# Another order of the units of a transformer kernel's loop and of its last two batches

### What is the reference?

```python
x = x + tanh(g_xattn[0]) * L0_xattn(layernorm(x), ctx, ctx)   # retention-like, A summed over the batches
x = x + tanh(g_ffn[0])   * L0_ffn(layernorm(x))               # relu MLP + softmax-weighted expert
x = x + tanh(g_xattn[1]) * L1_xattn(layernorm(x), ctx, ctx)   # 8 heads of 32 rows, softmax over 512
x = x + tanh(g_ffn[1])   * L1_ffn(layernorm(x))               # shared MLP + routed experts

# L1_xattn
qk = einsum('bdm,bdn->bmn', qh, kh) * scale
ret = einsum('bmn,bcn->bcm', softmax(qk, axis=-1), vh)
# L1_ffn
scores = sigmoid(x_flat @ w_gate)
_, topk_idx = top_k(scores, 6)
pos = position of each (token, k) in its expert's list; valid = pos < 256
x_disp[e, pos] = x_flat[token]
up = x_disp @ w_up; out_r = (silu(g) * v) @ w_down
routed = sum_k w[k] * out_r[e_k, pos_k]
```

### Which lines change?

ORDER is another permutation of the same kinds of units, some with another lag; a lag of one more means that the unit treats a batch one step later. STEPS goes from 6 to 7, so ENDING, which is written anew, begins one step later. F.upA of batch 0 now stands ahead of F.logits, so it takes over the wait for the weights.

```diff
--- before.py
+++ after.py
@@ -431,34 +431,28 @@
 
 
 ORDER = [(u.split("+")[0], int(u.split("+")[1])) for u in """
-F.out0+0 T.sum1a+2 T.Q7+2 F.stats+0 F.out1+0 T.V4+2 T.sum1b+2 T.S0+1 T.V5+2 F.norm+0 T.cT+1 T.S1+1 F.gateA+0 T.sum1c+2 F.turnA+0 T.S2+1
-T.A1+2 T.add0+2 R.send1+3 T.V6+2 T.V7+2 T.Z1+2 F.turnB+0 F.gateB+0 T.S3+1 T.P0+1 T.add1+2 R.acc+2 R.x0+3 R.stats+2 F.x1a+0 T.S4+1 R.x1+3
-T.M0+1 R.norm+2 F.x1b+0 T.Q0+1 R.turnA+2 F.stats2+0 R.turnB+2 R.keep+2 F.next+0 R.x2+3 T.Q1+1 T.sum0a+1 R.gates+2 F.turn2A+0 F.norm2+0
-R.send2+3 R.send3+3 F.turn2B+0 T.S5+1 R.x3+3 T.V0+1 F.logits+0 T.V1+1 F.best+0 T.S6+1 F.upA+0 R.sigmoid+2 T.S7+1 T.P1+1 F.upB+0 R.hot+2
-T.Q2+1 F.weight+0 T.M1+1 F.expert0+0 F.keys+0 T.Q3+1 F.expert1+0 R.pos+2 R.slots+2 R.places+2 T.Q4+1 T.sum0b+1 T.sum0c+1 F.down0+0 T.Q5+1
-F.down1+0 T.V2+1 R.send0+2 T.Q6+1 F.stats3+0 F.norm3+0 T.A0+1 T.Z0+1 T.V3+1
+F.out0+0 T.Q7+2 F.stats+0 F.out1+0 T.S0+1 T.V4+2 F.norm+0 T.V5+2 T.V6+2 T.cT+1 T.sum1c+2 T.S1+1 T.V7+2 R.send0+3 T.A1+2 F.turnA+0 F.turnB+0
+T.Z1+2 T.add1+2 R.send1+3 T.S2+1 R.x0+3 R.stats+2 F.gateA+0 F.gateB+0 T.S3+1 R.send2+3 R.x1+3 T.P0+1 R.norm+2 F.x1a+0 T.S4+1 T.M0+1 F.x1b+0
+F.stats2+0 F.norm2+0 R.turnA+2 R.turnB+2 R.x2+3 T.Q0+1 R.gates+2 T.Q1+1 T.V0+1 F.turn2A+0 F.turn2B+0 T.S5+1 T.sum0a+1 R.keep+3 R.send3+3
+R.x3+3 F.upA+0 T.S6+1 F.upB+0 R.sigmoid+2 T.S7+1 F.logits+0 F.best+0 F.weight+0 T.P1+1 F.expert0+0 R.hot+2 T.Q2+1 F.down0+0 T.sum0b+1
+R.acc+2 T.sum0c+1 T.Q3+1 T.M1+1 F.expert1+0 R.pos+2 T.Q4+1 R.slots+2 F.down1+0 T.V1+1 F.stats3+0 T.sum1a+1 R.places+2 T.Q5+1 F.norm3+0
+F.next+0 T.sum1b+1 T.V2+1 F.keys+0 T.A0+1 T.Z0+1 T.Q6+1 T.V3+1 T.add0+1
 """.split()]
-STEPS = 6
+STEPS = 7
 ENDING = [(u.split("/")[0], int(u.split("/")[1])) for u in """
-F.out0/6 T.sum1a/4 T.Q7/4 F.stats/6 F.out1/6 T.V4/4 T.sum1b/4 T.S0/5 T.V5/4 F.norm/6 T.cT/5 T.S1/5 F.gateA/6 T.sum1c/4 F.turnA/6 T.S2/5
-T.A1/4 T.add0/4 R.send1/3 T.V6/4 T.V7/4 T.Z1/4 F.turnB/6 F.gateB/6 T.S3/5 T.P0/5 T.add1/4 R.acc/4 R.x0/3 R.stats/4 F.x1a/6 T.S4/5 R.x1/3
-T.M0/5 R.norm/4 F.x1b/6 T.Q0/5 R.turnA/4 F.stats2/6 R.turnB/4 R.keep/4 F.next/6 R.x2/3 T.Q1/5 T.sum0a/5 R.gates/4 F.turn2A/6 F.norm2/6
-R.send2/3 R.send3/3 F.turn2B/6 T.S5/5 R.x3/3 T.V0/5 F.logits/6 T.V1/5 F.best/6 T.S6/5 F.upA/6 R.sigmoid/4 T.S7/5 T.P1/5 F.upB/6 R.hot/4
-T.Q2/5 F.weight/6 T.M1/5 F.expert0/6 F.keys/6 T.Q3/5 F.expert1/6 R.pos/4 R.slots/4 R.places/4 T.Q4/5 T.sum0b/5 T.sum0c/5 F.down0/6 T.Q5/5
-F.down1/6 T.V2/5 R.send0/4 T.Q6/5 F.stats3/6 F.norm3/6 T.A0/5 T.Z0/5 T.V3/5 F.out0/7 T.sum1a/5 T.Q7/5 F.stats/7 F.out1/7 T.V4/5 T.sum1b/5
-T.S0/6 T.V5/5 F.norm/7 T.cT/6 T.S1/6 F.gateA/7 T.sum1c/5 F.turnA/7 T.S2/6 T.A1/5 T.add0/5 R.send1/4 T.V6/5 T.V7/5 T.Z1/5 F.turnB/7 F.gateB/7
-T.S3/6 T.P0/6 T.add1/5 R.acc/5 R.x0/4 R.stats/5 F.x1a/7 T.S4/6 R.x1/4 T.M0/6 R.norm/5 F.x1b/7 T.Q0/6 R.turnA/5 F.stats2/7 R.turnB/5 R.keep/5
-F.next/7 R.x2/4 T.Q1/6 T.sum0a/6 R.gates/5 F.turn2A/7 F.norm2/7 R.send2/4 R.send3/4 F.turn2B/7 T.S5/6 R.x3/4 T.V0/6 F.logits/7 T.V1/6
-F.best/7 T.S6/6 F.upA/7 R.sigmoid/5 T.S7/6 T.P1/6 F.upB/7 R.hot/5 T.Q2/6 F.weight/7 T.M1/6 F.expert0/7 F.keys/7 T.Q3/6 F.expert1/7 R.pos/5
-R.slots/5 R.places/5 T.Q4/6 T.sum0b/6 T.sum0c/6 F.down0/7 T.Q5/6 F.down1/7 T.V2/6 R.send0/5 T.Q6/6 F.stats3/7 F.norm3/7 T.A0/6 T.Z0/6 T.V3/6
-T.sum1a/6 T.Q7/6 T.V4/6 T.sum1b/6 L.S0a/7 L.S0b/7 T.V5/6 T.cT/7 L.S1a/7 L.S1b/7 T.sum1c/6 L.S2a/7 L.S2b/7 T.A1/6 T.add0/6 R.send1/5 T.V6/6
-T.V7/6 T.Z1/6 L.S3a/7 L.S3b/7 L.P0/7 T.add1/6 R.acc/6 R.x0/5 R.stats/6 L.S4a/7 L.S4b/7 R.x1/5 L.M0/7 R.norm/6 L.Q0a/7 L.Q0b/7 R.turnA/6
-R.turnB/6 R.keep/6 R.x2/5 L.Q1a/7 L.Q1b/7 R.gates/6 R.send2/5 R.send3/5 L.S5a/7 L.S5b/7 R.x3/5 L.V0/7 L.V1/7 L.S6a/7 L.S6b/7 R.sigmoid/6
-L.S7a/7 L.S7b/7 L.P1/7 R.hot/6 L.Q2a/7 L.Q2b/7 L.M1/7 L.Q3a/7 L.Q3b/7 R.pos/6 R.slots/6 R.places/6 R.x0/6 R.x1/6 R.x2/6 R.x3/6 L.Q4a/7
-L.Q4b/7 L.Q5a/7 L.Q5b/7 L.V2/7 L.Q6a/7 L.Q6b/7 L.A0/7 L.V3/7 L.Q7a/7 L.Q7b/7 L.V4/7 L.V5/7 L.A1/7 L.add0/7 L.V6/7 L.V7/7 L.up0/7 L.up1/7
-L.add1/7 L.stats0/7 L.stats1/7 R.send0/6 R.send1/6 R.send2/6 R.send3/6 L.norm0/7 L.norm1/7 L.turn0/7 L.turn1/7 L.gates0/7 L.gates1/7
-L.sigmoid0/7 L.sigmoid1/7 L.hot0/7 L.hot1/7 L.pos0/7 L.pos1/7 L.up2/7 L.up3/7 L.up4/7 L.up5/7 L.up6/7 L.up7/7 L.slots0/7 L.slots1/7
-L.places0/7 L.places1/7 L.rows0/7 L.rows1/7
+F.out0/7 F.stats/7 T.Q7/5 F.out1/7 T.V4/5 T.S0/6 T.V5/5 F.norm/7 T.V6/5 T.sum1c/5 T.V7/5 T.S1/6 F.turnA/7 T.A1/5 F.turnB/7 T.Z1/5 T.add1/5
+T.S2/6 R.stats/5 F.gateA/7 R.keep/4 R.send0/4 F.gateB/7 T.S3/6 R.norm/5 F.x1a/7 T.S4/6 F.x1b/7 F.stats2/7 F.norm2/7 R.send1/4 R.send2/4
+R.turnA/5 T.P0/6 T.S5/6 R.turnB/5 R.gates/5 F.turn2A/7 F.turn2B/7 T.M0/6 F.logits/7 F.best/7 T.S6/6 F.upA/7 T.cT/6 T.S7/6 F.weight/7
+F.next/7 R.acc/5 F.expert0/7 R.sigmoid/5 T.Q0/6 F.upB/7 R.hot/5 T.Q1/6 T.P1/6 F.expert1/7 R.x0/4 T.Q2/6 T.V0/6 R.pos/5 T.M1/6 T.sum0a/6
+R.slots/5 T.V1/6 T.sum0b/6 T.Q3/6 F.down0/7 R.keep/5 T.Q4/6 F.down1/7 R.send3/4 T.sum0c/6 T.Q5/6 F.stats3/7 F.norm3/7 R.x1/4 T.V2/6 T.V3/6
+T.Q6/6 T.V4/6 T.Z0/6 T.Q7/6 T.sum1a/6 T.sum1b/6 T.V5/6 T.sum1c/6 F.keys/7 T.V6/6 T.add0/6 R.x2/4 T.A0/6 L.S0a/7 L.S0b/7 L.S1a/7 T.cT/7
+R.keep/6 L.S1b/7 R.acc/6 L.S2a/7 L.S2b/7 L.S3a/7 L.S3b/7 L.P0/7 T.V7/6 L.S4a/7 L.S4b/7 L.M0/7 T.Z1/6 L.Q0a/7 T.A1/6 R.places/5 L.Q0b/7
+T.add1/6 L.Q1a/7 L.Q1b/7 R.x3/4 L.Q2a/7 R.stats/6 L.Q2b/7 L.S5a/7 R.norm/6 R.x0/5 L.S5b/7 L.S6a/7 R.turnA/6 R.send0/5 R.send1/5 R.x1/5
+R.x2/5 R.turnB/6 L.S6b/7 R.gates/6 L.S7a/7 R.send2/5 L.S7b/7 L.P1/7 R.sigmoid/6 R.x3/5 L.V0/7 R.hot/6 L.Q3a/7 L.add0/7 R.send3/5 L.A0/7
+L.V1/7 R.slots/6 R.places/6 L.stats0/7 R.x0/6 R.x1/6 L.Q3b/7 L.M1/7 L.V2/7 L.norm0/7 L.V3/7 L.A1/7 L.Q4a/7 L.Q4b/7 R.pos/6 L.Q5a/7 L.add1/7
+L.Q5b/7 L.V4/7 L.Q6a/7 L.sigmoid0/7 L.stats1/7 L.hot0/7 L.norm1/7 L.Q6b/7 R.x2/6 L.slots0/7 L.V5/7 R.x3/6 L.places0/7 L.Q7a/7 L.sigmoid1/7
+L.rows0/7 L.hot1/7 L.Q7b/7 L.V6/7 L.rows1/7 L.V7/7 L.up0/7 L.up1/7 L.turn0/7 L.gates0/7 L.pos0/7 R.send0/6 L.turn1/7 R.send1/6 R.send2/6
+L.slots1/7 R.send3/6 L.gates1/7 L.pos1/7 L.up2/7 L.up3/7 L.up4/7 L.up5/7 L.up6/7 L.up7/7 L.places1/7
 """.split()]
 
 NW = 3
@@ -1280,6 +1274,8 @@
         def f_up(half):
             def stage(b):
                 pe.wait_ge(W["x2T_ok"], 2 * b + 2)
+                if b == 0:
+                    pe.wait_ge(v["ffn_in"], 16 * 4)
                 by_features(open_bank(f"F.up{'AB'[half]}", b), wupT, normT, half).then_inc(W["up_mm"], 1)
             return stage
 
```

### What does the profiler show before the change?

The page is one execution under the profiler, slowest core; times in us unless marked ns, Lnnn a source line. Parts: engine busy times, 40 slices in busy tenths (PEclk is TensorE's granted clock), DMA queues, the critical chain, the costliest instruction groups (busy, mean ns, idle before and its releaser), DMA issues.

```text
span 1148.1 us, 16391 instructions
## 1 busy us (share of the span) xinstructions
PE 1054.9 (92%) x6110; PEld 578.1 (50%) x6110; DVE 667.7 (58%) x1215; ACT 319.0 (28%) x446; POOL 580.5 (51%) x565
## 2 busy tenths in 40 slices
PE   6987989999999999999999997888999999999587
PEld 5975545454554454554545532247555555555232
DVE  2332363668778878687787785644334433443366
ACT  2411013223224133322232242320233333333121
POOL 1000005524877777787768778367455445545100
PEclk9988999999999999999999997698899999999799
DMA  5893049479473490581501306523899999984798
GB/s 181 297 385 142 0 145 407 171 268 384 176 273 120 151 335 11 201 294 42 206 29 47 120 19 237 185 110 130 302 362 331 375 351 343 368 316 165 302 420 341
DMA packets 93051, 259.60 MB, mean 226 GB/s; under 512 B 13727, under 2 KB 14111, under 8 KB 92208
## 3 DMA queue, kind: packets, MB, share of 16 engines
q1 hardware_dynamic: 40112, 145.26, 34.6%
q10 hardware_dynamic: 31872, 62.92, 14.4%
q0 software_dynamic: 20992, 50.42, 11.7%
HBM read 128.93 MB, written 138.00 MB: 232 GB/s over the span
## 4 chain that ended last, share of the span: by engine, by line
PE 80%; DMA 7%; DVE 6%; issue 2%; POOL 2%; ACT 2%; SPq 1%; POOLq 0%; ACTq 0%; DVEq 0%
PE banks L1215 18%; PE banks L1223 11%; PE banks L1726 10%; PE banks L1737 6%; PE banks L1712 6%; DMA e_eo<-y_d 5%; PE banks L1308 5%; PE banks L1378 5%; PE banks L1396 4%; PE banks L1237 3%; PE banks L1335 2%; DVE t_nmx L1005 1%; PE banks L1209 1%; PE banks L399 1%; ACT t_probs L807 1%
## 5 line engine op out<-in xcount | busy, mean ns | idle before, releaser
L1596 POOL DMA_INDIRECT y_d<-e_eo,e_ids x128 | 124.8, 975 | 130.2 <-DVE e_eo L1665 98.4
L704 POOL TENSOR_TENSOR t_psum<-t_psum,t_probs 128x512 f32<-128x512 f32 x112 | 141.1, 1291 | 33.2 <-ACT t_probs L807 31.9
L1005 DVE TENSOR_REDUCE t_nmx<-banks 128x4 f32<-128x2048 f32 x56 | 128.1, 2287 | 40.7 <-PE banks L1308 40.7
L807 ACT ACTIVATE t_probs<-banks 128x2048 f32<-128x2048 f32 x56 | 105.2, 1878 | 148.2 <-PE banks L1381 148.2
L716 POOL DMA_INDIRECT xs_d<-r_norm,r_xaddr x96 | 96.0, 1000 | 42.3 <-issue 26.6
L747 POOL DMA_INDIRECT ids_d<-r_tokk,r_addr x84 | 82.9, 987 | 49.0 <-DVEq L1158 26.9
L676 POOL TENSOR_TENSOR f_rstd<-f_veps,mhalf 128x2 f32<-128x2 f32 x24 | 17.0, 707 | 148.5 <-DVE f_veps L906 148.5
L1712 PE MATMUL banks<-ident,e_xg 128*128 128x128 f32 x512 | 72.2, 285 | 4.4 <-DMA e_xg<-xs_d 4.3
L1308 PE MATMUL banks<-b_key,b_qry 32*128 32x512 f32 x448 | 64.0, 641 | 13.1 <-DVE t_nmx L1005 11.2
L704 POOL TENSOR_TENSOR t_psum<-t_probs,t_probs 128x512 f32<-128x512 f32 x56 | 71.9, 1319 | 7.0 <-ACT t_probs L807 6.5
L1378 PE MATMUL banks<-b_qry,b_key 32*128 32x512 f32 x448 | 63.9, 640 | 8.4 <-ACT t_probs L807 8.4
(11 more groups left out here) (225 smaller groups left out, 1757.6 us busy)
## 6 DMA issues: line engine op xcount, KB each, us to landing
xs_d<-zero ACTq DMA_DIRECT2D x32, 1024.0 KB, 8.4
e_xg<-xs_d SPq DMA_DIRECT2D x32, 1024.0 KB, 10.1
y_d<-zero ACTq DMA_DIRECT2D x24, 1024.0 KB
e_xg<-y_d SPq DMA_DIRECT2D x16, 768.0 KB, 14.3
e_eo<-y_d SPq DMA_DIRECT2D x16, 768.0 KB, 14.7
wo<-in_wud SPq DMA_DIRECT2D x8, 768.0 KB, 6.0
wupT<-in_wud SPq DMA_DIRECT2D x8, 768.0 KB, 6.6
wdnT<-in_wud SPq DMA_DIRECT2D x8, 768.0 KB, 7.5
```

What stands on the lines that cost most here:

```text
L704: ins = g_.tensor_tensor(psum0[:, q, :], first[:, q, :], probs[s % NP][:, q, :], ALU.add)
L807: A(probs[s % NP][:, :, :], quad[:, :, :], ACT.Exp, scale=SCALE1).then_inc(W["exp_ok"], 1)
L1005: V.tensor_reduce(nmx[g][:, m, :], quad[:, :, :], axis=AX.X, op=ALU.max, negate=True).then_inc(W["mx_ok"], 1)
L1596: g_.indirect_dma_start(out=y_d, out_offset=bass.IndirectOffsetOnAxis(ap=ids[:, HC * p + n:HC * p + n + 1], axis=0), in_=eo[u][:, n, :], i ...
```

### What were the times without the change?

| | us |
|---|---|
| median of 3 runs | 1153.51 (1152.86 to 1154.8) |
| the profiled execution, its time | 1149.99 |
| the profiled execution, its span | 1148.1 |
| TensorE (PE) busy | 1054.9 (92%) |
| VectorE (DVE) busy | 667.7 (58%) |
| GpSimd (POOL) busy | 580.5 (51%) |
| ScalarE (ACT) busy | 319.0 (28%) |

### What was predicted before the run?

TensorE was taken to bound the kernel. Loop 0, first step +1, experts' start +1 and row stall +3.5 gave +5.5 us, rounded down to +4: 1157.5 us, 8 times in 10 between 1145 and 1170.

### What happened to the run time?

The kernel now needs 1.5% more time.

The kernel after takes 1171.58 us (median of 9 runs), beside 1153.06 us for the kernel before in the same comparison: 1.0152 times as long, with a 95% interval of 1.0127 to 1.0178, or 17.5 us at the ratio. The profiled execution took 1171.94 us, with a span of 1170.2 us, and the mean granted clock was 0.952.

The account below looks back on a forecast made before the run.

Parts of the forecast that it names:

- The loop costs nothing: Steady steps, 200 to 690 us: shorter waits for maxima (8.5 us before) and longer ones for exponentials (6.4 us) sum to zero.
- A wait costs what it lasts: Whole sum: added waits enter once at their length, such as 3.5 us for rows, without lower clock behind them.
- The first step costs 1 us: First step: gate products no longer fill the wait for the norm, +1 us.
- The way from the last attention product to the experts costs 1 us: Last batch's end: last x rows leave about 5 us earlier, but TensorE reaches L.up2 later; experts start about 1 us later.
- A stall of 3.5 us for the rows of pair 4: Experts' start: loads behind 12 moved scatters (15 us) issue 10 us later, land near 833; TensorE stalls about 3.5 us.
- The order of the last batches may save some waits: Last batches: possible saved waits, the reason for rounding the sum of +5.5 us down to +4.
- The strongest way to the other side: 700 to 750 us: denser TensorE keeps its clock up, worth up to 16 us, ending near 1143 us; faster: 0.34.

### Why was the prediction wrong?

The main cause of the outcome is the new order of the loop's units, whose waits the trace shows at the border of two steps; next to it stands a load that waits behind another one at the experts' start. With the order of before in the first six steps and the new ending kept, the kernel took 1161.6 us, 9.0 us less by the ratios (1.0152 to 1.0074). With only the rows of the experts' pairs 4 to 6 loaded ahead of the ids, it took 1162.0 us, 7.3 us less (1.0152 to 1.0089). The two are 16.3 of the 17.5 us, each uncertain by about 4 us; they were measured apart, and no run had both. In the trace the kernel after is 16.2 us behind by the last batch's F.norm.

The prediction said +4 us, 1157.5 us with a range up to 1170, and the time was 1171.58 us. Point by point:

- **The loop costs nothing: this is the step that failed.** With the 1 us of the first step the forecast was +1 us for the loop, and the trace shows 16.2 us up to the last F.norm. The prediction set shorter waits for maxima against longer ones for exponentials and called the sum zero. The trace shows the opposite of both: the waits for exponentials fell from 6.4 to 2.3 us, and those for maxima grew from 8.5 to 12.3 us. Waits for GpSimd's sums, 4.2 us, came on top. TensorE does have more to do between the score products T.S0 and T.S1 (24 value products instead of 8; T.V5 stood there before, T.V4 and T.V6 are the new ones), but the prediction looked only at that, and not at what stands in VectorE's and GpSimd's queues at that time. R.places, VectorE's work on where rows go, now stands there ahead of F.norm3, T.A0, F.stats and T.S0's maxima, so these start 3 us after their product instead of at once. And F.gateA, 3.7 us of products that wait for neither engine there, was taken out of the border. That this place matters was shown by moving F.gateA alone in the loop of the kernel before to where the new order has it: 1153.1 became 1170.2 us, and from the third batch on a step took 82.0 instead of 78.5 us. In the new order itself neither repair helped alone: R.places put back alone took 1190.2 us, since GpSimd's sums then start later, and F.gateA put back without R.places (with the first step of before) took 1173.5 us. Both together, with the first step of before and the rows' loads put first, took 1153.4 us. How much of the 16.2 us is due to each of the two, no run separates, and the 1.0 to 1.5 us a step that remain with both put back stay unexplained.
- **A wait costs what it lasts: a term left out.** The prediction counted each wait once. In one step of the kernel after, a gap of 2.6 us was followed by 4.7 us at a granted clock of 0.63, and the 452 products of a step took 77.6 instead of 76.1 us in two steps of three; in the third the clock stayed at 1.00 behind the same gap. With F.gateA moved alone in the kernel before the new waits are 1.8 us a step and the lower clock 1.6 us more.
- **The first step costs 1 us, as the gate products no longer fill the wait for the norm: the mechanism was right, the size too small.** The second batch's F.norm starts 3.5 us later than before, behind a wait of 3.6 us for the norm. With F.gateA moved alone in the kernel before it starts 3.6 us later as well. The trace of a kernel with only that step in its old order is 3.3 us earlier than the kernel after from the third batch on; its time, 1168.5 us at a ratio of 1.0151 to before, does not resolve it.
- **The way from the last attention product to the experts costs 1 us: right in size,** 45.5 us before and 46.7 us after. It is made up otherwise: the wait of 4.3 us for the first rows is gone, TensorE waits 3.9 us more for VectorE and ScalarE, and it is busy for 1.7 us more, at a clock of 0.82 instead of 0.87.
- **A stall of 3.5 us for the rows of pair 4: the mechanism was right, the size off.** The loads were issued 11.1 us later against the experts' start, where 9 us had been forecast, and TensorE waited 6.5 us. The 12 scatters that moved behind the last rows took the forecast 15 us, but the last rows left only 1.4 us earlier, counted from the last batch's L.up0, where the forecast had 5 us. The forecast also let the experts' first products take as long as before, but they were 1.3 us quicker: before, they ran behind the wait for the first rows at a clock of 0.89, and now at 1.00. Behind the gap the clock was at 0.50 (1.2 GHz) for 5 us more. Undone alone it was worth 7.3 us by the ratios and 8.8 us between the two spans.
- **The order of the last batches may save some waits: right,** 4.0 us in the trace. About 3 us of it stayed when the loop was the old one.
- **The strongest way to the other side,** a denser stretch with its clock up from 700 to 750 us, came about in its first half only. From the last F.norm to the last batch's L.up0 TensorE is idle for 7.2 instead of 13.4 us, but the granted clock is 0.88 in both kernels. From 725 to 750 us it rose from 0.59 to 0.73 and from 700 to 725 us it fell from 0.76 to 0.73, but the kernel after runs 16 us behind there, so these windows hold other work. The 4.0 us are all that it gave.

On the clock, the Trainium skill (TensorE: Matmul & The Clock Gate, section What's actually happening) says that the throttled state is the default and activity releases it, with 1.2 GHz in the one state and 2.4 GHz in the other. The trace agrees: 0.50 right behind the gap of 6.5 us, and 1.00 in the same 5 us with the gap removed. By that rule 0.63 is a stretch that holds both levels.

### What carries over to other kernels?

Where every engine takes its part of a common order, look at the place where steady steps meet, and write down for each engine what stands between the last thing it waits for and the thing that TensorE waits for. Moving a product away from there that waits for no other engine can cost nearly its whole duration though all its work is still done: 3.4 us a step for the 3.7 us of F.gateA in the kernel before, about half of it waits and half the lower clock behind them. Putting it back helped only where it stood ahead of the longest wait. Also follow each load to what stands ahead of it in its own queue: the rows of pair 4 needed nothing of the ids, and moving scatters on GpSimd delayed them because of that order: with the loads ahead of the ids the wait was gone.

### What did the runs show of the hardware that wasn't expected?

The durations of some VectorE instructions differ with what GpSimd does at that time. The same two b_qry instructions in the kernel after:

```profile
214.67 1.00 DVE L989 TENSOR_SCALAR b_qry<-f_xs,f_mv,f_rstd 128x512 f32<-128x512 f32 x2 [0.81 <-POOL f_rstd L670]
...
459.19 2.98 DVE L989 TENSOR_SCALAR b_qry<-f_xs,f_mv,f_rstd 128x512 f32<-128x512 f32 x2
```

and GpSimd beside them:

```profile
215.62 4.97 POOL L698 TENSOR_TENSOR t_psum<-t_probs,t_probs 128x512 f32<-128x512 f32 x4 [0.99 <-ACT t_probs L801]
...
455.49 4.97 POOL L698 TENSOR_TENSOR t_psum<-t_probs,t_probs 128x512 f32<-128x512 f32 x4 [0.74 <-ACT t_probs L801]
460.61 5.59 POOL L698 TENSOR_TENSOR t_psum<-t_psum,t_probs 128x512 f32<-128x512 f32 x4
```

Where the sums start only as they end, the two take 1.00 us; where sums run all along, 2.98 us. The maxima, which read PSUM, took 2.27 to 2.29 us in every step, beside running sums too. The Trainium skill (SBUF — State Buffer, section SBUF: two separate sides) says that VectorE and GpSimd share one pair of ports under an exclusive lock, which a VectorE instruction needs when it has two inputs in SBUF or runs in a mode that uses two ports, and that whichever comes second waits for the whole instruction. The size fits: the two lost 1.98 us, less than two of GpSimd's additions of 1.3 us. That it is the lock was argued from the trace, and no run tested it. It hardly sets the two orders apart, since the same two instructions take 2.99 us in the kernel before as well, and VectorE's busy time is 62.4 to 62.5 us in the steps of before shown above and 64.8, 62.5 and 62.6 us in those of after.
